# Decoder layer with two routed stages: a fifth gather buffer, other places for record writes, column reads and late routing

## The chip, the cores and the metric

The program runs on one core of a Trainium2 chip. Its metric is device time in microseconds (us) per execution; lower is better. The core has TensorE (PE in the profile), VectorE (DVE), ScalarE (ACT), GpSimd (POOL) and SyncE (SP), each with its own queue of instructions in a fixed order, and 16 DMA engines that they share. Engines wait for each other through semaphores.

## The reference

One decoder layer on 4 x 512 tokens of width 512, in float32: a gated linear recurrence, a stage that picks one of four experts by token number, and a stage that picks two of eight experts by logits.

```python
x = x + _L0_attn_ref(_layernorm(x))          # project i, f, g; scan gate*o + i_in; project out
x = x + _L0_xattn_ref(_layernorm(x), token_ids, ctx, ctx, ctx)
#   expert_ids = minimum(tid // (VOCAB // E), E - 1); y = (silu(h Wg) * (h Wu)) Wd, E = 4
x = x + _L0_ffn_ref(_layernorm(x), gate_w, fc1_w, fc1_b, fc2_w, fc2_b, alpha)
#   probs = softmax(x @ gate_w); top_k 2 of 8; share normed, times alpha[e]
#   y_e = gelu(x fc1_w[e] + fc1_b[e]) fc2_w[e] + fc2_b[e]; out = sum of share_e * y_e
```

## The kernel before, in words

Every product of two float matrices is done in three passes of a high and a low half (`three`, lines 700 to 702), so most matrix work stands at L700 to L702 whatever stage it is of.

**Stage one** (to about 216 us of the span) projects, scans and projects back, four batches in a row.

**Stage two** works on 19 blocks of 128 tokens (`NB2`), each of one expert. Block j is gathered from DRAM by an indirect DMA on POOL (`gather2`, L565, tile x_rows, 4 KB a row: the normed row and its residual), turned on TensorE (`turn_in2`, L865), multiplied (`z2`), gated, turned and multiplied again (`out2`), and VectorE adds the residual out of the gathered rows (`x2`, L1603). POOL scatters the sum (`scatter_x2`, L581), and takes a root (`root3`, L572 and L574) for the norm that ScalarE writes (L1180, tile x_norm). SP stores that normed block (L449). TensorE turns it (`turn_x3`, L857) for the logits. There are four buffers for gathered rows, taken in turn, so `gather2(j)` waits until x2 of block j - 4 is done. In the same steps ScalarE and VectorE split sixteen expert matrices into halves (L1138 and L1594); SP loads one matrix a step.

**Routing** of stage three runs beside stage two, in five groups of blocks (`GROUPS`, 3, 3, 3, 5 and 5 blocks). For each VectorE makes the two choices (`first_choice`, `second_choice`), TensorE ranks them (`ranks3`, L818 to L822, tile mask_both), VectorE makes places and shares (`places`, `shares`; shares waits for `second_exp` on POOL, L589), and POOL writes one record (slot, row, share) per choice and block into a table in DRAM (`place`, L599, 128 rows of 12 bytes each). `PLACES2` and `PLACES3` say in which step of stage two and three POOL writes which: step: (group, first, count). From the first three groups (9 blocks, 18 records) the early list is made, 11 blocks of stage three; from all of them the late list (`late_list`), 28 blocks. SP then reads the table's columns into SBUF (`read_columns`, L456 and L457), in parts that `COLUMNS` bounds, each with a semaphore of its own.

**Stage three** works on 39 blocks (`NB3`). Block j is gathered (`gather3`, L647, tile x_rows in the trace too), turned, multiplied (`z3`), copied by VectorE (hidden_pre, L1824), turned, run through Gelu on ScalarE (L1199, L1205), split (`low_hidden3`, L1838, tile hidden_T), multiplied (`out3`), given its bias and share (`biased_y3`, L1831 and L1834, tile y_rows) and added to the output rows by an indirect DMA with add (`add3`, L656). Each add waits for the one before to land. VectorE has two buffers for y.

The order on each engine is the order of the code, and it decides who is queued behind whom. POOL's step j of stage two is:

```python
gather2(j + 3)                  # then second_exp, if j in EXPS2
if j == 18: gather3(2)
scatter_x2(j - 1); root3(j - 1)
if j == 17: gather3(0); gather3(1)
if j in PLACES2: place(*PLACES2[j])
```

and its step j of stage three: `gather3(j + 3)`, at j = 3 `second_exp(4)`, the records of `PLACES3`, `add3(j - 1)`. A gather that is the first of a part waits for all columns of that part. VectorE's step j of stage three is `hidden3(j)`, `low_x3(j + 1)`, `first_bias(j + 1)`, `low_hidden3(j)`, `biased_y3(j - 1)`, and then in steps 1 to 4 the routing of the last group. SP reads the first columns in step 16, when the 18 early records have landed, and the next in step 17, with the store of a normed block between.

## Time and profile before

| | us |
|---|---|
| median of 3 runs | 670.61 |
| lowest, highest | 667.25, 672.06 |
| the profiled execution | 669.94 |
| its span in the profile | 668.2 |
| TensorE busy in the span | 589.4 (88%) |
| VectorE, ScalarE, POOL busy | 443.1, 339.5, 256.3 |
| mean granted clock of TensorE | 0.965 |

Times in the profile are microseconds from the start of the span. An instruction's row says when it started, how long it took, its engine and line, what it wrote out of what, and in brackets how long the engine was idle before it and what ended that. "issue" there means that the profile shows nothing that it waited for; it can be a wait for a DMA's landing. The granted clock is 1.00 at 2.4 GHz and 0.50 at 1.2 GHz. For a DMA that POOL issues, the row's time is that of the issue; when it lands is shown apart.

### The profile page before, as it was taken

To read this page: it belongs to the slowest core of one execution; us is meant where nothing else is said; L and a number is where in the kernel's file an instruction comes from. 1 tells how busy PE (TensorE), PEld (TensorE's weight loads), DVE (VectorE), ACT (ScalarE), POOL (GpSimd) and SP (SyncE) were. 2 spreads that over 40 slices of the span, in tenths; PEclk is the share of its full clock that TensorE was granted. 3 is DMA by queue.
4 is the path that set the end of the run, shared out by engine and by line. 5 is a ranking of instruction groups with operands and counts; after the bars stand their busy time and mean duration, and the time that the engine had idled before them with its cause. 6 is when DMAs were issued, how large, how long until landed. Compare 5 with 4: busy or idle time off the path is not lost.

```text
span 668.2 us, 10530 instructions
## 1 busy us (share of the span) xinstructions
PE 589.4 (88%) x3073; PEld 379.4 (57%) x3073; DVE 443.1 (66%) x875; ACT 339.5 (51%) x543; POOL 256.3 (38%) x255
## 2 busy tenths in 40 slices
PE   2986999899899799997989859889999999999981
PEld 2764877787778646664545525445455555555530
DVE  6787588778789567788658834655456556655540
ACT  2755656756655257675555515344444454444430
POOL 3011102201102225478575647465444444344421
PEclk9999999899899799999889979999999999999996
DMA  8964544854303756889898336767655544454432
GB/s 298 322 229 157 198 164 165 299 189 183 127 0 127 265 188 228 280 285 204 237 216 243 111 117 111 140 131 115 134 97 94 93 80 84 93 95 82 81 46 31
DMA packets 57077, 105.91 MB, mean 159 GB/s; under 512 B 11968, under 2 KB 12096, under 8 KB 57024
## 3 DMA queue, kind: packets, MB, share of 16 engines
q1 hardware_dynamic: 35424, 55.10, 27.1%
q0 software_dynamic: 14208, 35.46, 24.2%
q10 hardware_dynamic: 7392, 14.68, 5.9%
q8 instruction: 29, 0.48, 0.3%
q14 instruction: 24, 0.20, 0.1%
HBM read 75.60 MB, written 29.62 MB: 157 GB/s over the span
## 4 chain that ended last, share of the span: by engine, by line
PE 42%; DVE 17%; DMA 16%; issue 8%; POOL 7%; ACT 6%; SPq 2%; POOLq 0%; DVEq 0%; ACTq 0%
PE bank L700 12%; PE bank L701 12%; PE bank L702 12%; DMA out_rows<-x_rows,row_of_slot 10%; PE bank L857 5%; DMA out_rows<-y_rows,slot_row_of_block 3%; DVE scan_state L1264 3%; DMA slots_dram<-slot_row_of_choice,place_of_choice 2%; DVE scan_state L1267 2%; DVE scan_input L1258 2%; DVE scan_state L1271 2%; DVE scan_input L1255 2%; ACT sigmoid_o L1081 2%; POOL x_rows L565 1%; DVE mixed_T L1274 1%
## 5 line engine op out<-in xcount | busy, mean ns | idle before, releaser
L656 POOL DMA_INDIRECT out_rows<-y_rows,slot_row_of_block x39 | 62.0, 1589 | 115.6 <-PE bank L857 59.7
L1838 DVE SCALAR_TENSOR_TENSOR hidden_T<-hidden,scales_i,hidden_T 128x512 f16<-128x512 f32 x39 | 29.3, 751 | 92.6 <-ACT hidden_T L1205 92.6
L1199 ACT ACTIVATE hidden<-bank,fc_bias_of_block,undo 128x128 f32<-128x128 f32 x156 | 58.7, 456 | 50.1 <-PE bank L857 50.1
L700 PE MATMUL bank<-x_norm_T,attn_w 128*128 128x512 f32 x192 | 76.7, 400 | 7.0 <-ACT g_squared L1089 4.3
L701 PE MATMUL bank<-x_norm_T,attn_w 128*128 128x512 f32 x192 | 75.3, 392 | 0.0
L702 PE MATMUL bank<-x_norm_T,attn_w 128*128 128x512 f32 x192 | 75.3, 392 | 0.0
L1146 ACT ACTIVATE x_T<-bank 128x512 f16<-128x512 f32 x39 | 23.3, 597 | 82.8 <-PE bank L857 82.8
L700 PE MATMUL bank<-expert_w,hidden_T 128*128 x156 | 59.7, 383 | 2.8 <-DVE y_rows L1831 2.7
L700 PE MATMUL bank<-expert_w,x_T 128*128 x156 | 59.6, 382 | 0.7 <-DVE x_T L1626 0.6
L702 PE MATMUL bank<-expert_w,hidden_T 128*128 x156 | 59.9, 384 | 0.0
L701 PE MATMUL bank<-expert_w,hidden_T 128*128 x156 | 59.8, 384 | 0.0
L701 PE MATMUL bank<-expert_w,x_T 128*128 x156 | 59.6, 382 | 0.0
L702 PE MATMUL bank<-expert_w,x_T 128*128 x156 | 59.4, 381 | 0.0
L551 POOL TENSOR_TENSOR ctx_stage<-ctx_stage,g_squared 128x512 f32<-128x512 f32 x12 | 15.9, 1321 | 113.2 <-ACT g_squared L1089 113.2
L647 POOL DMA_INDIRECT x_rows<-x_rows_dram,slot_row_of_block x39 | 40.9, 1049 | 21.9 <-issue 11.7
L599 POOL DMA_INDIRECT slots_dram<-slot_row_of_choice,place_of_choice x38 | 41.1, 1081 | 14.0 <-issue 13.1
L700 PEld LDWEIGHTS bank<-x_norm_T,attn_w 128*128 128x128 f32 x192 | 36.4, 190 | 17.5 <-ACT g_squared L1089 6.8
L702 PEld LDWEIGHTS bank<-x_norm_T,attn_w 128*128 128x128 f32 x192 | 36.4, 189 | 7.9
L701 PEld LDWEIGHTS bank<-x_norm_T,attn_w 128*128 128x128 f32 x192 | 36.5, 190 | 7.2
L565 POOL DMA_INDIRECT x_rows<-x_rows_dram,row_of_slot x19 | 22.4, 1180 | 32.3 <-DVE x_rows L1603 20.1
L1626 DVE SCALAR_TENSOR_TENSOR x_T<-bank,x_T 128x512 f16<-128x512 f32 x39 | 26.9, 691 | 10.7 <-ACT x_T L1146 7.1
L581 POOL DMA_INDIRECT out_rows<-x_rows,row_of_slot x19 | 24.6, 1296 | 20.8 <-issue 18.1
(281 smaller groups left out, 1403.4 us busy)
## 6 DMA issues: line engine op xcount, KB each, us to landing
to_measure<-in_expert_w ACTq DMA_DIRECT2D x14, 1024.0 KB, 5.5
raw<-in_expert_w SPq DMA_DIRECT2D x10, 1024.0 KB, 8.6
x_rows_dram<-x_norm SPq DMA_DIRECT2D x27, 256.0 KB, 2.2
ctx_stage<-in_expert_w SPq DMA_DIRECT2D x6, 1024.0 KB, 7.9
attn_raw<-in_ctxT SPq DMA_DIRECT2D x4, 1024.0 KB, 12.9
x_residual<-in_x SPq DMA_DIRECT2D x16, 256.0 KB, 4.2
x_rows_dram<-x_residual SPq DMA_DIRECT2D x16, 256.0 KB, 3.7
x_norm<-in_x SPq DMA_DIRECT2D x3, 1024.0 KB, 7.2
```

What stands on the lines that cost most here:

```text
L565: pool.indirect_dma_start(out=x1g[:, j % 4, :], out_offset=None, in_=rows, in_offset=bass.IndirectOffsetOnAxis(ap=row2[:, j:j + 1], axis=0 ...
L581: pool.indirect_dma_start(out=out, out_offset=bass.IndirectOffsetOnAxis(ap=row2[:, j:j + 1], axis=0), in_=x2b[:, j % 2, :], in_offset=None ...
L599: pool.indirect_dma_start(out=table, out_offset=bass.IndirectOffsetOnAxis(ap=place_i[:, k, t:t + 1], axis=0), in_=vals[:, k, t, :], in_off ...
L647: pool.indirect_dma_start(out=xg[j % 4][:, :], out_offset=None, in_=rows, in_offset=bass.IndirectOffsetOnAxis(ap=cols[:, j, 0:1], axis=0), ...
L656: pool.indirect_dma_start(out=out, out_offset=bass.IndirectOffsetOnAxis(ap=cols[:, j, 1:2], axis=0), in_=yb[:, j % 2, :], in_offset=None, ...
L700: pe.matmul(dst, lhs_lo, rhs[0], start=(n == 0), stop=False)
L701: pe.matmul(dst, lhs_hi, rhs[0], start=False, stop=False)
L702: return pe.matmul(dst, lhs_hi, rhs[1], start=False, stop=last)
L857: last = pe.transpose(dst[:, c * P:(c + 1) * P], src[:, c * P:(c + 1) * P], ident[:, :])
L1199: act.activation(hg[:, part], ps_ht[:, part], ACT.Gelu, bias=b1j[:, j % 2, c:c + 1], scale=undo[:, 0:1]).then_inc(hg_done, 1)
L1626: dve.scalar_tensor_tensor(xgT[:, 1, :], ps_xt[:, :], X_SCALE, xgT[:, 0, :], ALU.mult, ALU.subtract).then_inc(xgT_lo, 1)
L1838: dve.scalar_tensor_tensor(hgT[:, 1, :], hg[:, :], h_scale, hgT[:, 0, :], ALU.mult, ALU.subtract).then_inc(hgT_lo, 1)
```

## The change

It has four parts.

1. A fifth buffer for the rows gathered in stage two, x_rows_more. It lies where matrix 12 comes later and where stage one had mixed_T. `ROWS2` says which buffer each block takes: blocks 4 and 9 the fifth, blocks 0 to 13 come round after five blocks, blocks 14 to 18 after four. POOL waits for stage one's last projection before the first use, ScalarE waits before matrix 12 for the x2 of the last.
2. The records of groups 0 and 1 are written two per step in steps 8 to 13, not three per step in steps 8, 9, 11 and 12. Those of the last group are written as 2, 3, 3, 2 in steps 3 to 6 of stage three, not as 4, 3, 3 in steps 4 to 6.
3. The first part of the columns has three columns, not two.
4. The routing of the last group on VectorE stands ahead of `low_hidden3` in its step, not behind `biased_y3`, and `late_list` is cut in two, `late_ends` in step 4 and the rest in step 5.

```diff
-COLUMNS = (0, 2, EARLY3, EARLY3 + 3, EARLY3 + 8, NB3)
+COLUMNS = (0, 3, EARLY3, EARLY3 + 3, EARLY3 + 8, NB3)
+ROWS2 = (2, 3, 0, 1, 4, 2, 3, 0, 1, 4, 2, 3, 0, 1, 2, 3, 0, 1, 2)
...
+    x1g_more = nc.alloc_sbuf_tensor_at("x1_rows_more", [P, 2 * D], f32, offset=REG_A + 12 * 8192)
+
+    def x1g(j):
+
+        return x1g4[:, ROWS2[j], :] if ROWS2[j] < 4 else x1g_more[:, :]
+
+    def earlier_rows(j):
+
+        return [i for i in range(j) if ROWS2[i] == ROWS2[j]]
...
-                wait(pool, x2_done, j - 3)
+                if j == ROWS2.index(4):
+                    pool.wait_ge(y_done, T16)
+                wait(pool, x2_done, 1 + max(earlier_rows(j), default=-1))
...
-            PLACES2 = {8: (0, 0, 3), 9: (0, 3, 3), 11: (1, 0, 3), 12: (1, 3, 3), 14: (2, 0, 3), 15: (2, 3, 3), 19: (3, 0, 4)}
-            PLACES3 = {0: (3, 4, 3), 1: (3, 7, 3), 4: (4, 0, 4), 5: (4, 4, 3), 6: (4, 7, 3)}
+            PLACES2 = {8: (0, 0, 2), 9: (0, 2, 2), 10: (0, 4, 2), 11: (1, 0, 2), 12: (1, 2, 2), 13: (1, 4, 2),
+                       14: (2, 0, 3), 15: (2, 3, 3), 19: (3, 0, 4)}
+            PLACES3 = {0: (3, 4, 3), 1: (3, 7, 3), 3: (4, 0, 2), 4: (4, 2, 3), 5: (4, 5, 3), 6: (4, 8, 2)}
...
                 act.wait_ge(wraw_in[m % 3], 16 * (m // 3 + 1))
+                if m == 12:
+                    act.wait_ge(x2_done, NB2 - ROWS2[::-1].index(4))
...
-                if j < NB3:
-                    low_hidden3(j)
-                if j - 1 in COLUMNS and j <= NB3:
-                    part = COLUMNS.index(j - 1)
-                    dve.wait_ge(cols_in[part], 16 * (COLUMNS[part + 1] - COLUMNS[part]))
-                if j >= 1:
-                    biased_y3(j - 1)
                 if j == 1:
                     first_choice(4)
                 if j == 2:
...
                     places(4)
                     shares(4)
                 if j == 4:
+                    late_ends()
+                if j == 5:
                     late_list()
+                if j < NB3:
+                    low_hidden3(j)
+                if j - 1 in COLUMNS and j <= NB3:
+                    part = COLUMNS.index(j - 1)
+                    dve.wait_ge(cols_in[part], 16 * (COLUMNS[part + 1] - COLUMNS[part]))
+                if j >= 1:
+                    biased_y3(j - 1)
```

What this does to the order on the engines is shown at three places. The first is POOL's queue in stage two, from the records at the end of step 9 to the scatter of step 11; x_rows<-x_rows_dram is a gather, slots_dram<- a record write, out_rows<- a scatter. Before:

```order
L599 DMA slots_dram<-slot_row_of_choice,place_of_choice 19072x3 x3
L565 DMA x_rows<-x_rows_dram,row_of_slot_91 128x1024
L589 TENSOR_TENSOR second_exp<-euler,best_logits 128x3
L581 DMA out_rows<-x_rows,row_of_slot_91 2176x512
L572 TENSOR_TENSOR rstd_132<-var_eps_131,minus_half 128x1
L574 TENSOR_TENSOR minus_mean_rstd_134<-rstd_132,minus_mean_133 128x1
L565 DMA x_rows<-x_rows_dram,row_of_slot_91 128x1024
L581 DMA out_rows<-x_rows,row_of_slot_91 2176x512
```

and after the change:

```order
L614 DMA slots_dram<-slot_row_of_choice,place_of_choice 19072x3 x2
L580 DMA x_rows<-x_rows_dram,row_of_slot_91 128x1024
L604 TENSOR_TENSOR second_exp<-euler,best_logits 128x3
L596 DMA out_rows<-x_rows,row_of_slot_91 2176x512
L587 TENSOR_TENSOR rstd_132<-var_eps_131,minus_half 128x1
L589 TENSOR_TENSOR minus_mean_rstd_134<-rstd_132,minus_mean_133 128x1
L614 DMA slots_dram<-slot_row_of_choice,place_of_choice 19072x3 x2
L580 DMA x_rows<-x_rows_dram,row_of_slot_91 128x1024
L596 DMA out_rows<-x_rows,row_of_slot_91 2176x512
```

Two records stand ahead of the first gather instead of three, and two new ones ahead of the second.

The second place is POOL's queue at the first gathers of stage three (steps 17 and 18 of stage two), with the semaphores that each waits for. Before:

```order
L647 DMA x_rows_188<-x_rows_dram,slot_row_of_block 128x512 [waits x2_done,x3_stored1,cols_in0,x3_stored0]
L647 DMA x_rows_189<-x_rows_dram,slot_row_of_block 128x512 [waits x2_done]
L589 TENSOR_TENSOR second_exp<-euler,best_logits 128x5 [waits shares_done,second_done]
L647 DMA x_rows_190<-x_rows_dram,slot_row_of_block 128x512 [waits x2_done,x3_stored1,cols_in1,x3_stored0]
L581 DMA out_rows<-x_rows,row_of_slot_91 2176x512 [waits x2_done,x2_stored]
L572 TENSOR_TENSOR rstd_132<-var_eps_131,minus_half 128x1 [waits x3_done,var3]
L574 TENSOR_TENSOR minus_mean_rstd_134<-rstd_132,minus_mean_133 128x1 [waits root3_done]
```

and after:

```order
L663 DMA x_rows_189<-x_rows_dram,slot_row_of_block 128x512 [waits x2_done,x3_stored1,cols_in0,x3_stored0]
L663 DMA x_rows_190<-x_rows_dram,slot_row_of_block 128x512 [waits x2_done]
L604 TENSOR_TENSOR second_exp<-euler,best_logits 128x5 [waits shares_done,second_done]
L663 DMA x_rows_191<-x_rows_dram,slot_row_of_block 128x512 [waits x2_done]
L596 DMA out_rows<-x_rows,row_of_slot_91 2176x512 [waits x2_done,x2_stored]
L587 TENSOR_TENSOR rstd_132<-var_eps_131,minus_half 128x1 [waits x3_done,var3]
L589 TENSOR_TENSOR minus_mean_rstd_134<-rstd_132,minus_mean_133 128x1 [waits root3_done]
```

The wait for cols_in1 has left the third gather, which stands ahead of a scatter and a root; the order is the same.

The third place is VectorE's queue in step 3 of stage three, from the copy of the bias on. The operations from terms_of_choices to slot_row_of_choice are places and shares, hidden_T is low_hidden3, y_rows is biased_y3. Before:

```order
L1819 COPY fc_bias_of_block<-fc_bias_columns 128x4
L1838 SCALAR_TENSOR_TENSOR hidden_T<-hidden_160,scales_i,hidden_T 128x512
L1831 SCALAR_TENSOR_TENSOR y_rows<-bank,undo,early_bias_194 128x512
L1834 TENSOR_SCALAR y_rows<-y_rows,slot_row_of_block 128x512
L1684 TENSOR_TENSOR terms_of_choices<-bank,masks_of_choices 128x80
L1687 TENSOR_REDUCE rank_of_choice<-terms_of_choices 128x10
L1692 SCALAR_TENSOR_TENSOR rank_of_choice<-expert_of_choice,rank_of_choice 128x10
L1695 TENSOR_TENSOR place_of_choice<-rank_of_choice,place_if_not_real 128x2x5
L1702 TENSOR_TENSOR terms_of_choices<-masks_of_choices,alpha_rows 128x80
L1704 TENSOR_REDUCE alpha_of_choice<-terms_of_choices 128x10
L1706 TENSOR_SCALAR share_of_choice<-second_exp 128x5
L1707 RECIPROCAL share_of_choice<-share_of_choice 128x5
```

and after:

```order
L1841 COPY fc_bias_of_block<-fc_bias_columns 128x4
L1702 TENSOR_TENSOR terms_of_choices<-bank,masks_of_choices 128x80
L1705 TENSOR_REDUCE rank_of_choice<-terms_of_choices 128x10
L1710 SCALAR_TENSOR_TENSOR rank_of_choice<-expert_of_choice,rank_of_choice 128x10
L1713 TENSOR_TENSOR place_of_choice<-rank_of_choice,place_if_not_real 128x2x5
L1720 TENSOR_TENSOR terms_of_choices<-masks_of_choices,alpha_rows 128x80
L1722 TENSOR_REDUCE alpha_of_choice<-terms_of_choices 128x10
L1724 TENSOR_SCALAR share_of_choice<-second_exp 128x5
L1725 RECIPROCAL share_of_choice<-share_of_choice 128x5
L1726 TENSOR_TENSOR share_of_choice<-second_exp,share_of_choice 128x5
L1727 TENSOR_TENSOR slot_row_of_choice<-share_of_choice,alpha_of_choice 128x2x5
L1860 SCALAR_TENSOR_TENSOR hidden_T<-hidden_160,scales_i,hidden_T 128x512
```

Places and shares have moved ahead of hidden_T and y_rows; the same was done in the steps around it.

## Rows read from the trace of the kernel before

**Rows 1.** Busy us by stretch: from:to, length, each engine, granted clock, DMA, GB/s.
```profile
306.00:400.00 94.00, 75.89 (x458) 44.74 (x459) 63.27 (x151) 47.16 (x55) 60.78 (x62) 0.93 0.70 184
400.00:480.00 80.00, 70.75 (x388) 38.98 (x387) 43.28 (x102) 34.03 (x70) 47.51 (x42) 1.00 0.68 129
480.00:640.00 160.00, 160.00 (x849) 86.80 (x847) 93.43 (x160) 74.77 (x160) 68.17 (x52) 1.00 0.48 88
```

**Rows 2.** TensorE's waits, 270 to 480 us: us, times, longest.
```profile
PE bank L865 <- DMA x_rows<-x_rows_dram,row_of_slot: 9.6, 4, 4.7
PE bank L857 <- ACT x_norm L1180: 6.5, 3, 5.4
PE bank L857 <- DVE hidden_pre L1824: 4.5, 2, 3.1
PE bank L857 <- DMA x_rows<-x_rows_dram,slot_row_of_block: 3.3, 2, 1.7
PE bank L818 <- DVE mask_both L1674: 3.3, 5, 1.9
```

**Rows 3.** Order of time, POOL: start, us, instruction, idle before it and what ended it.
```profile
296.12 1.03 POOL L565 DMA_INDIRECT x_rows<-x_rows_dram,row_of_slot  x1 [1.41 <-DMA out_rows<-x_rows,row_of_slot]
...
306.08 0.97 POOL L599 DMA_INDIRECT slots_dram<-slot_row_of_choice,place_of_choice  x1 [0.31 <-issue]
307.36 2.88 POOL L565 DMA_INDIRECT x_rows<-x_rows_dram,row_of_slot  x1 [0.30 <-issue]
...
324.99 1.04 POOL L565 DMA_INDIRECT x_rows<-x_rows_dram,row_of_slot  x1 [2.44 <-DVE x_rows L1603]
329.00 2.90 POOL L581 DMA_INDIRECT out_rows<-x_rows,row_of_slot  x1 [2.96 <-issue]
...
352.21 1.04 POOL L565 DMA_INDIRECT x_rows<-x_rows_dram,row_of_slot  x1 [0.85 <-DVE x_rows L1603]
357.08 1.97 POOL L581 DMA_INDIRECT out_rows<-x_rows,row_of_slot  x1 [3.83 <-issue]
...
364.41 1.00 POOL L565 DMA_INDIRECT x_rows<-x_rows_dram,row_of_slot  x1 [0.31 <-issue]
```

**Rows 4.** Order of time, VectorE.
```profile
307.01 2.34 DVE L1594 SCALAR_TENSOR_TENSOR expert_w<-raw,scale_of_matrix,expert_w 128x2048 f16<-128x2048 f32 x1
```

**Rows 5.** From issue to landing: the gathers of L565, then the records of L599.
```profile
DMA to landing us min/median/max: 4.1/7.7/11.3
...
DMA to landing us min/median/max: 3.3/6.0/11.5
```

**Rows 6.** Order of time: SP, POOL, ScalarE, 378 to 397 us.
```profile
378.76 1.49 SPq L457 DMA_DIRECT2D slot_row_of_block<-slots_dram  x2
...
381.47 9.41 SPq L457 DMA_DIRECT2D slot_row_of_block<-slots_dram  x9
...
382.42 2.35 POOL L647 DMA_INDIRECT x_rows<-x_rows_dram,slot_row_of_block  x1 [0.76 <-issue]
...
393.07 1.01 POOL L647 DMA_INDIRECT x_rows<-x_rows_dram,slot_row_of_block  x1 [5.80 <-DMA x_rows_dram<-x_norm]
394.38 1.00 POOL L581 DMA_INDIRECT out_rows<-x_rows,row_of_slot  x1 [0.30 <-issue]
...
396.30 0.81 ACT L1180 ACTIVATE x_norm<-x_rows,minus_mean_rstd,rstd 128x512 f32<-128x512 f32 x1 [7.39 <-POOL minus_mean_rstd L574]
```

**Rows 7.** Order of time: POOL, VectorE, TensorE, 424 to 441 us.
```profile
424.43 1.61 POOL L656 DMA_INDIRECT out_rows<-y_rows,slot_row_of_block  x1 [4.56 <-DMA out_rows<-y_rows,slot_row_of_block]
...
427.36 1.22 POOL L589 TENSOR_TENSOR second_exp<-euler,best_logits 128x5 f32<-128x5 f32 x1
...
440.12 1.66 POOL L656 DMA_INDIRECT out_rows<-y_rows,slot_row_of_block  x1 [0.31 <-issue]
...
429.02 0.75 DVE L1838 SCALAR_TENSOR_TENSOR hidden_T<-hidden,scales_i,hidden_T 128x512 f16<-128x512 f32 x1 [2.47 <-ACT hidden_T L1205]
...
430.85 0.38 PE L700 MATMUL bank<-expert_w,hidden_T 128*128 x1
```

22 lines of the change are left out of this document (13 added, 9 removed).

## The prediction

> **What bounds the kernel now.** I read busy time by stretch first, then whom TensorE waited for, then POOL, SP and VectorE in order of time around those waits. By stretch [rows 1] TensorE is busy for all of 160.00 us from 480 to 640 us, at the full clock, and nothing in the change can shorten that. From 306 to 400 us it is busy for 75.89 of 94 us, so 18.1 us idle, and the mean granted clock is 0.93: 7% of 94 us, 6.6 us of work, are lost to the half clock (1.2 instead of 2.4 GHz). From 400 to 480 us it is idle for 9.25 us, at the full clock. About 34 us are to be had in all, and the change works on just these two stretches.
>
> The waits of TensorE between 270 and 480 us name them [rows 2]. 9.6 us, in four waits, are for rows gathered for the second stage (x_rows). 6.5 us, one wait of them 5.4, are for the normed block that ScalarE writes (L1180). 3.3 us are for rows gathered for the third stage. 3.3 us are for mask_both (one of 1.9) and 4.5 us for the copy hidden_pre (3.1 and 1.4): in both VectorE is late because it worked on routing. I spread the clock loss of 6.6 us over four idle stretches, 1.65 each: two at the gathers, one at the 5.4 us wait, and one, which I leave, at the first gather of stage three.
>
> **Part A: fifth buffer, and records two per step.** In stage two POOL issues, per block, a gather, a scatter of x2 rows, two small operations, and in some steps three record writes. I measure a POOL step from gather start to gather start [rows 3]. From 296.12 to 364.41 there are seven steps, 68.3 us. Of these the first, with three records, is 11.2 us, and the last, with three, 12.2. One record write is 1.28 us (306.08 to 307.36), and a gather behind three of them is that much later.
>
> What the new order takes away and adds. Blocks 8, 9, 11 and 12 lose one record write each: 4 x 1.3 = -5.2. Blocks 10 and 13 get two each, with the 0.6 us of waiting that precedes a group: 2 x 3.2 = +6.4. Behind these two blocks the gathers stood waiting for x2_done, 2.44 us (324.99) and 0.85 us (352.21); the records now fill that time: -3.3. The scatters behind those gathers (329.00, 357.08) waited 2.96 and 3.83 us for the landing of the scatter before; as POOL comes 3.2 us later to them, 2.96 and 3.2 of it are absorbed: -6.2. The sum is -8.3 us over the seven steps.
>
> The fifth buffer itself I cost at nothing. Only the gathers up to block 13 ask for an older x2 by it; for the last five the buffer comes round after four blocks as before. Of those it helps, the gather of 296.12 stood waiting 1.41 us, the next two came behind records and waited for no x2, and the earlier ones are not among those that TensorE waited for. A start 1.4 us sooner at 296.12 is taken up by the scatter behind it, which waits for a landing. If it is not taken up, A gains 1.4.
>
> Against the -8.3 stands POOL's contention with VectorE. While VectorE ran its 2.34 us weights operation at 307.01 [rows 4], the gather issue at 307.36 took 2.88 us instead of 1.0 [rows 3]. POOL's issues get new places against these operations; I take one meeting more in every fifth of them, which is 2.3 us: six blocks, one issue of each, at 1.9 us, is 11.4, and a fifth of that 2.3. That leaves **A = -6.0**. TensorE takes it one for one, since its turn of the last gathered block waits for the gather of 364.41. Bounds: nothing, if the records in the queue hold up a gather's landing whatever their order (a record takes 3.3 to 11.5 us to land, a gather 4.1 to 11.3) [rows 5]; and 12.9, the 9.6 us and two clock losses.
>
> The Trainium skill (SBUF — State Buffer, "Who interferes with whom") speaks against moving gathers ahead: a VectorE instruction with two SBUF inputs, as this weights operation is, blocks a GpSimd instruction that reads SBUF. The trace agrees for the gather of 307.36, 2.88 us against 1.0. If all six gathers behind blocks 8 to 13 met it in full, 6 x 1.9 = 11.4 us would eat A. It does not show at 324.99 and 352.21, so I hold to 2.3.
>
> Two new waits cost nothing. The wait for y_done lies ahead of the gather in POOL's block 1, whose row is used three blocks later. ScalarE's wait ahead of matrix 12 asks in block 14 for an x2 of block 9; behind it would stand the matrix and the silu of the next block.
>
> **Part B: three columns in the first part.** SP reads two columns (378.76), stores a block, then reads nine (381.47, 9.41 us) [rows 6]. The third gather of stage three waits for all nine and is issued at 393.07, 5.80 us late. Behind it in POOL's queue stands the scatter of 394.38, behind that root and shift, then ScalarE's norm at 396.30, and so TensorE's 5.4 us [rows 2]. With the third column in the first part this gather has no wait of its own. The first gather (382.42) comes later by one column, 9.41 / 9 = 1.05 us, and TensorE's wait for it grows as much. The third gather comes at 393.07 - 5.80 + 1.05 = 388.3, 4.75 us earlier, and so does the norm, at 391.55 instead of 396.30, done at 392.4. TensorE had ended its work 5.4 us before the norm's end, at 391.7, and ends it now at 392.8. So its start moves from 397.1 to 392.8, 4.3 us, and with the idle stretch goes one clock loss, 1.65: **B = -5.9**. Bounds: -4.3 without the clock, -7.0 if the third column costs nothing.
>
> **Part C: routing beside Gelu, late records in other steps.** In each step of stage three VectorE waits about 2.5 us for ScalarE's Gelu and copy (L1838) [rows 7]. In front of low_hidden3, the routing lies in that wait, and each piece is shorter than it: the second choice held TensorE up for 1.9 us, the whole late_list for 3.1, and that one is cut in two. This can remove 1.9 + 1.4 + 3.1 us. The last late record comes in a group of two instead of three, so the columns behind it come sooner: up to 1.6 of the stage-three gather waits. That is 8.0 us [rows 2].
>
> Two things take of it. First, shares needs exp_done, and POOL issues second_exp at 427.36, behind the add of 424.43, which waited 4.56 us for the landing of the add before; it ends at 428.6 [rows 7]. Before, VectorE asked after low_hidden3 (429.02) and two more operations. Now it asks before, and that step itself begins 1.9 us sooner, while POOL's adds keep their pace. VectorE ends shares about 1.2 us behind second_exp, at 429.8, where low_hidden3 could have run at 429.0 - 1.9 = 427.1: 2.7 us late. TensorE's slack is from its end, 429.77, to 430.85, 1.1 us, so it waits 1.6 us, and about 0.8 for the hidden_pre behind it: +2.4. Queued behind it are low_hidden3, the biased y and the next hidden_pre. Second, with TensorE faster, the chain of adds catches it: from 424.43 to 440.12 two adds are 7.8 us apart, with records between, against steps of about 6, and VectorE may be only two adds ahead. I let that and the late columns give back half of the 5.6 left, 2.6 us, rounded down for the one record fewer. **C = -8.0 + 2.4 + 2.6 = -3.0**. Bounds: -8.0, and +1.0 if both waits cost near twice as much.
>
> **Sum.** -6.0 - 5.9 - 3.0 = -14.9 us. The profiled execution took 669.94 us (span 668.2); the median of the runs shown is 670.61, 0.7 above it and within their spread of 5 us. 669.9 - 14.9 = 655.0 us, 2.2% faster.
>
> **Rivals.**
> *The gather waits go altogether* (A = -12.9). For it: half of the 9.6 us is one wait behind one gather [rows 2]. Against it: POOL has as many instructions as before. 669.9 - 12.9 - 5.9 - 3.0 = 648.1. Chance 0.18.
> *POOL stays as late as it was* (A = 0): the records are as many, and issues that meet the weights operation are stretched like the one of 2.88 us. 669.9 - 8.9 = 661.0. Chance 0.17. The skill's rule above would bring this about.
> *Only the column edit works* (A = C = 0), so most of the change does not do what it says: exp_done and the adds eat C. For it: POOL's 4.56 us ahead of an add. Against it: the 3.1 us wait has its cause on VectorE alone. 664.0. Chance 0.11.
> *Slower*: a POOL step with two records lasts as long as one with three. Six steps of L and one of 12.2 us then stand against 68.3. The kernel is slower once 6 L + 12.2 - 68.3 exceeds the 8.9 of B and C, L over 10.8, and by 1% from L = 12.0. The steps with three are 11.2 and 12.2 and hold 1.3 more. At L = 12.1 it takes 677.5 us. Chance 0.04.
> *My forecast*: 0.50, by itself 651 to 659.
>
> **The numbers.** 1% is 6.7 us, about what a measurement of this kernel can tell. Faster by more (under 663.9): forecast and the first two rivals, less 0.02 for their edges, 0.83. Within 1%: the third and those edges, 0.13. Slower: 0.04. The range, 646 to 665, takes in all but the slow rival; of the bounds it leaves out that all three parts give their most, 669.9 - 12.9 - 7.0 - 8.0 = 642.
>
> **What would show it.** A: gathers of blocks 11 to 18 spread over some 62 us instead of 68.3, TensorE's waits for x_rows at about half of 9.6 us, fewer half-clock stretches. If gather issues of 2 us and more become common, the second rival. B: no wait for columns at the third stage-three gather, and TensorE's wait for the norm under 1.5 us. C: mask_both and the 3.1 us wait gone, but VectorE idle some 3 us at share_of_choice (L1724 now) for POOL. I would be wrong if TensorE waits some us for y_rows, which says that the adds bind, or for the first stage-three gather well over 3 us.

## The result and the profile after

| | before | changed |
|---|---|---|
| median, us (10 runs each) | 669.43 | 664.91 |
| lowest, highest | 667.25, 673.34 | 661.08, 666.91 |
| ratio | | 0.9913 (0.9887 to 0.9939) |
| the profiled execution | 669.94 | 661.26 |
| its span | 668.2 | 659.5 |

The kernel is 0.9% faster, 5.8 us by the ratio, where 2.2% (14.9 us) was forecast. Two further comparisons gave 0.9851 (0.9801 to 0.9902) and 0.9917 (0.9865 to 0.9969). Here and below a median is of all executions and a ratio leaves out those more than 1.5% above the fastest of their kernel, so the two can give different gains. The profiled execution is among the three fastest of the ten, so its gain of 8.7 us overstates the kernel's; a table below sets it beside other executions.

Busy time by stretch of the changed kernel (from:to, length, PE, PEld, DVE, ACT, POOL, granted clock, DMA share, GB/s), to be held against [rows 1]:

```profile
306.00:400.00 94.00, 76.93 (x469) 44.62 (x468) 61.43 (x150) 49.51 (x61) 60.17 (x66) 0.96 0.74 181
400.00:480.00 80.00, 73.29 (x397) 39.71 (x396) 47.19 (x107) 33.21 (x73) 44.71 (x39) 1.00 0.65 123
480.00:640.00 160.00, 157.53 (x829) 84.53 (x827) 89.78 (x156) 73.90 (x158) 69.53 (x51) 1.00 0.50 87
```

TensorE gains 1.0 us of work and 0.03 of clock between 306 and 400, and 2.5 us between 400 and 480. Little of the 34 us that were to be had is gone. Whom it waited for, 270 to 480 us, against [rows 2]:

```profile
PE bank L881 <- DMA x_rows<-x_rows_dram,row_of_slot: 9.1, 4, 3.5
PE bank L873 <- ACT x_norm L1198: 5.6, 5, 2.8
PE bank L873 <- DMA x_rows<-x_rows_dram,slot_row_of_block: 4.2, 4, 1.7
PE bank L716 <- DVE y_rows L1853: 3.6, 1, 3.6
```

The waits for stage two's rows are as long as before (9.1 against 9.6). The one wait of 5.4 us for the norm is gone, but five others sum to 5.6, the longest 2.83 us. hidden_pre (4.5 us) and the mask_both of 1.9 are gone, and y_rows, 3.6 us in one piece, is new.

The column edit did on GpSimd what was forecast. The changed kernel's POOL, in order of time (start, us, instruction, idle before it):

```profile
380.75 2.98 POOL L663 DMA_INDIRECT x_rows<-x_rows_dram,slot_row_of_block  x1 [2.06 <-DMA slot_row_of_block<-slots_dram]
...
386.42 1.02 POOL L663 DMA_INDIRECT x_rows<-x_rows_dram,slot_row_of_block  x1 [0.19 <-issue]
387.74 1.00 POOL L596 DMA_INDIRECT out_rows<-x_rows,row_of_slot  x1 [0.30 <-issue]
...
417.94 1.60 POOL L672 DMA_INDIRECT out_rows<-y_rows,slot_row_of_block  x1 [5.11 <-DMA out_rows<-y_rows,slot_row_of_block]
...
420.86 1.22 POOL L604 TENSOR_TENSOR second_exp<-euler,best_logits 128x5 f32<-128x5 f32 x1
```

The third gather (386.42) has no wait of its own; in [rows 6] it had 5.80. The last two rows show the new wait: second_exp behind an add that stood 5.11 us for a landing. VectorE and TensorE behind it:

```profile
422.18 0.17 DVE L1724 TENSOR_SCALAR share_of_choice<-second_exp 128x5 f32<-128x5 f32 x1 [4.45 <-POOL second_exp L604]
```
```profile
424.56 0.39 PE L716 MATMUL bank<-expert_w,hidden_T 128*128 x1 [3.61 <-DVE y_rows L1853]
```

In stage two the waits on POOL moved. What POOL waited for from 296 to 366 us, before and then changed ("issue" ahead of out_rows is the wait for the landing of the scatter before):

```profile
POOL out_rows L581 <- issue: 10.0, 8, 3.8
...
POOL x_rows L565 <- DVE x_rows L1603: 3.3, 2, 2.4
```
```profile
POOL out_rows L596 <- issue: 12.4, 7, 9.0
...
POOL out_rows L596 <- DMA out_rows<-x_rows,row_of_slot: 4.0, 1, 4.0
```

The waits for x2 (3.3) are gone, as forecast. The scatters wait 16.4 us (12.4 and 4.0) instead of 10.0, where the sum had them lose 6.2. The longest of these waits is also where TensorE's 2.83 us for a norm come from, since the root for the norm stands behind the scatter in POOL's queue:

```profile
338.94 0.98 POOL L596 DMA_INDIRECT out_rows<-x_rows,row_of_slot  x1 [8.97 <-issue]
...
341.71 0.66 PE L873 MATMUL bank<-ident,x_norm 128*128 128x128 f32 x4 [2.83 <-ACT x_norm L1198]
```

### The profile page after: what moved, and what is told of

Its sections match the earlier page's. It is cut to its first block and busy times, and to the rows that moved or that the text cites. A ratio compares the mean times of both kernels' runs of the same rounds, so it can differ in the third digit from the quotient of the medians.

```text
span 659.5 us, 10534 instructions
## 1 busy us (share of the span) xinstructions
PE 586.4 (89%) x3073; PEld 375.6 (57%) x3073; DVE 441.5 (67%) x875; ACT 339.4 (51%) x543; POOL 254.2 (39%) x255
## 5 line engine op out<-in xcount | busy, mean ns | idle before, releaser
L672 POOL DMA_INDIRECT out_rows<-y_rows,slot_row_of_block x39 | 64.3, 1650 | 114.2 <-issue 54.4
L1860 DVE SCALAR_TENSOR_TENSOR hidden_T<-hidden,scales_i,hidden_T 128x512 f16<-128x512 f32 x39 | 29.3, 751 | 82.1 <-ACT hidden_T L1223 82.0
L716 PE MATMUL bank<-x_norm_T,attn_w 128*128 128x512 f32 x192 | 76.7, 399 | 6.4 <-ACT g_squared L1105 4.6
L717 PE MATMUL bank<-x_norm_T,attn_w 128*128 128x512 f32 x192 | 75.5, 393 | 0.0
L1164 ACT ACTIVATE x_T<-bank 128x512 f16<-128x512 f32 x39 | 23.3, 597 | 82.6 <-PE bank L873 82.6
L663 POOL DMA_INDIRECT x_rows<-x_rows_dram,slot_row_of_block x39 | 41.4, 1062 | 13.8 <-issue 11.8
L716 PEld LDWEIGHTS bank<-x_norm_T,attn_w 128*128 128x128 f32 x192 | 36.4, 190 | 17.2 <-ACT g_squared L1105 7.0
L614 POOL DMA_INDIRECT slots_dram<-slot_row_of_choice,place_of_choice x38 | 37.4, 985 | 15.3 <-issue 13.1
L596 POOL DMA_INDIRECT out_rows<-x_rows,row_of_slot x19 | 21.9, 1152 | 47.9 <-DMA out_rows<-x_rows,row_of_slot 18.6
L1046 ACT ACTIVATE to_measure<-to_measure 128x2048 f32<-128x2048 f32 x16 | 30.7, 1922 | 0.9 <-ACT to_measure L1033 0.5
## 6 DMA issues: line engine op xcount, KB each, us to landing
attn_raw<-in_ctxT SPq DMA_DIRECT2D x4, 1024.0 KB, 13.7
```

What stands on the lines that cost most here:

```text
L596: pool.indirect_dma_start(out=out, out_offset=bass.IndirectOffsetOnAxis(ap=row2[:, j:j + 1], axis=0), in_=x2b[:, j % 2, :], in_offset=None ...
L614: pool.indirect_dma_start(out=table, out_offset=bass.IndirectOffsetOnAxis(ap=place_i[:, k, t:t + 1], axis=0), in_=vals[:, k, t, :], in_off ...
L663: pool.indirect_dma_start(out=xg[j % 4][:, :], out_offset=None, in_=rows, in_offset=bass.IndirectOffsetOnAxis(ap=cols[:, j, 0:1], axis=0), ...
L672: pool.indirect_dma_start(out=out, out_offset=bass.IndirectOffsetOnAxis(ap=cols[:, j, 1:2], axis=0), in_=yb[:, j % 2, :], in_offset=None, ...
L716: pe.matmul(dst, lhs_lo, rhs[0], start=(n == 0), stop=False)
L717: pe.matmul(dst, lhs_hi, rhs[0], start=False, stop=False)
```

## Four stretches, by which all executions are compared

The starts of four instructions cut the span, the same ones in every kernel. For before they are TensorE's ranking of group 1 and its turn of the last normed block but two:

```profile
305.93 0.19 PE L818 MATMUL bank<-tokens_so_far,ones_bf 128*128 128x32 bf16 x1 [0.42 <-DVE mask_both L1674]
...
384.80 0.65 PE L857 MATMUL bank<-ident,x_norm 128*128 128x128 f32 x4 [0.59 <-ACT x_norm L1180]
```

and the first, the fourteenth and the last low_hidden3 on VectorE:

```profile
408.19 0.75 DVE L1838 SCALAR_TENSOR_TENSOR hidden_T<-hidden,scales_i,hidden_T 128x512 f16<-128x512 f32 x1 [2.66 <-ACT hidden_T L1205]
...
496.30 0.75 DVE L1838 SCALAR_TENSOR_TENSOR hidden_T<-hidden,scales_i,hidden_T 128x512 f16<-128x512 f32 x1 [2.47 <-ACT hidden_T L1205]
...
647.49 0.75 DVE L1838 SCALAR_TENSOR_TENSOR hidden_T<-hidden,scales_i,hidden_T 128x512 f16<-128x512 f32 x1 [3.37 <-ACT hidden_T L1205]
```

The stretches are **lead-in** (to the first of them), **stage two**, **crossing**, and **first 13 steps**. Then 25 steps take 151.2 us (6.05 a step) in 15 of the 18 executions and 151.6 to 151.9 in three. In us:

| kernel | lead-in | stage two | crossing | first 13 steps | last low_hidden3 at |
|---|---|---|---|---|---|
| before | 305.9 | 78.9 | 23.4 | 88.1 | 647.5 |
| changed, three executions | 302.3, 302.8, 302.5 | 82.1, 75.6, 82.6 | 15.7, 17.9, 14.4 | 87.6, 88.6, 91.3 | 638.9, 636.1, 642.3 |
| e1 columns alone, two | 304.9, 302.0 | 79.5, 80.6 | 18.0, 18.8 | 93.3, 92.6 | 646.8, 646.0 |
| e2 records of stage two alone | 302.4 | 76.7 | 23.9 | 90.4 | 644.7 |
| e3 fifth buffer alone, two | 302.3, 304.4 | 83.0, 77.0 | 21.5, 23.8 | 87.7, 87.1 | 645.7, 643.5 |
| e4 routing alone | 304.5 | 79.7 | 24.0 | 87.3 | 646.8 |
| e5 changed, second_exp early | 303.6 | 76.7 | 16.1 | 86.2 | 633.8 |
| e8 as e5, four buffers, two | 302.4, 304.8 | 74.8, 75.5 | 18.9, 16.1 | 86.5, 84.3 | 633.8, 631.8 |
| e9 before, loads halved | 303.5 | 76.4 | 23.7 | 87.6 | 642.4 |
| e11 as e8, five x3 buffers | 302.1 | 75.9 | 17.2 | 93.0 | 639.4 |
| e12 before, 12 early records out | 302.1 | 66.3 | 23.7 | 92.5 | 635.7 |
| e13 as e8, 20 late records out | 305.8 | 81.4 | 15.7 | 79.8 | 633.9 |
| e14 changed, four buffers | 302.5 | 80.2 | 18.0 | 89.7 | 642.3 |

The lead-in tells how to read the 8.7 us of the profiled pair: 3.6 of them are there, and e1, one kernel, has 304.9 in one execution and 302.0 in the other. That part is chance. It also shows the scatter of stage two: one and the same kernel took 82.1, 75.6 and 82.6 us.

## The experiments

### The parts one by one

Each is the kernel before with one part of the change. e1 is one line:

```diff
-COLUMNS = (0, 2, EARLY3, EARLY3 + 3, EARLY3 + 8, NB3)
+COLUMNS = (0, 3, EARLY3, EARLY3 + 3, EARLY3 + 8, NB3)
```

> Only the first part of the columns has three columns instead of two; all else is as before. Landing theory (the order of records on GpSimd gains nothing in stage two; the time there hangs on how long GpSimd's transfers take to land beside SyncE's 1 MB matrix loads; so nearly all of the measured 5.8 us is the column edit): 4.5 to 7 us faster than before, and the wait of TensorE for the normed block of 5.4 us is under 1.5. Rival, order theory (two records per step do give about 6 us, and the profiled execution of the changed kernel only met one long landing by chance): then little of the 5.8 us is left for the columns, 0 to 2 us faster.

Measured: 665.28 us against 670.12, ratio 0.9898 (0.9843 to 0.9953). In its profile the long wait for the norm is gone. So most of the result is this line, as the landing theory had it; the order theory had left 0 to 2 us for it. But its stretch "first 13 steps" is 5 us longer than before's. The profiled execution is the slowest of the six, and this loss is looked at again below.

e2 is the line of PLACES2:

```diff
-            PLACES2 = {8: (0, 0, 3), 9: (0, 3, 3), 11: (1, 0, 3), 12: (1, 3, 3), 14: (2, 0, 3), 15: (2, 3, 3), 19: (3, 0, 4)}
+            PLACES2 = {8: (0, 0, 2), 9: (0, 2, 2), 10: (0, 4, 2), 11: (1, 0, 2), 12: (1, 2, 2), 13: (1, 4, 2),
+                       14: (2, 0, 3), 15: (2, 3, 3), 19: (3, 0, 4)}
```

> Only the records of groups 0 and 1 are written two per step in steps 8 to 13 instead of three in steps 8, 9, 11 and 12; four buffers. Landing theory: within 2 us of before, and again a scatter that waits some us for the landing of the one before it. Order theory: 4 to 6 us faster, and the gathers of blocks 11 to 18 spread over 62 us instead of 68.3.

Measured: 667.89 against 670.12, ratio 0.9976 (0.9939 to 1.0012), an interval that includes 1, no change. That lies between the two theories. Stage two is 2.2 us shorter, about a third of the forecast 6.0, and the gathers of blocks 11 to 18 spread over 67.0 us (292.61 to 359.60), not 62. The scatters of blocks 9 to 13 show why, before and then in e2:

```profile
320.64 1.03 POOL L581 DMA_INDIRECT out_rows<-x_rows,row_of_slot  x1 [0.23 <-issue]
...
339.55 0.99 POOL L581 DMA_INDIRECT out_rows<-x_rows,row_of_slot  x1 [0.30 <-issue]
...
349.46 1.02 POOL L581 DMA_INDIRECT out_rows<-x_rows,row_of_slot  x1 [0.18 <-issue]
```
```profile
316.38 1.03 POOL L581 DMA_INDIRECT out_rows<-x_rows,row_of_slot  x1 [1.76 <-issue]
...
323.36 0.99 POOL L581 DMA_INDIRECT out_rows<-x_rows,row_of_slot  x1 [0.88 <-issue]
...
333.94 0.99 POOL L581 DMA_INDIRECT out_rows<-x_rows,row_of_slot  x1 [2.84 <-issue]
...
343.94 1.02 POOL L581 DMA_INDIRECT out_rows<-x_rows,row_of_slot  x1 [1.83 <-issue]
...
351.95 2.29 POOL L581 DMA_INDIRECT out_rows<-x_rows,row_of_slot  x1 [1.91 <-issue]
```

The two waits that the prediction named (329.00 and 357.08 in [rows 3], 2.96 and 3.83 us) fell to 0.88 and 1.91. The three others, each behind a group that has one record fewer now, rose from 0.7 us together to 6.4.

e3 is the fifth buffer with ROWS2 and its two waits, and nothing else. It ran twice:

> Only the fifth buffer for gathered rows, records, columns and routing as before. Both theories: within 1.5 us of before, since only the gather of 296 us stood waiting for an older block. A third theory, that the earlier gathers are what makes the landings longer, expects 2 us slower or more, with gathers or scatters that land in over 12 us.

> The fifth buffer alone, once more on another chip. The first time it was 3.0 us slower by the medians, with an interval that just touched no change, and a scatter issued at 302 us landed in 16.6 us. If the earlier gather is what holds that scatter up, it again lands in over 13 us (9 to 12 in the kernels with four buffers), and the kernel is 1 to 4 us slower. If it was chance: no scatter over 12 us, and the time within 1.5 us of before.

Measured: 673.14 against 670.12 (ratio 1.0030, 0.9997 to 1.0063), and on another chip 670.71 against 670.22 (1.0000, 0.9972 to 1.0028). The scatter of block 8, issued at 302.5 us, landed in 16.6. In the second profile it was issued at 304.4; its landing is not recorded, but the start of the next scatter puts it at some 14.9 us. In before the longest landing of any of the 19 was 9.3. In all complete kernels with four buffers the scatter of block 8 took at most 13.0 us (9.3 in before, 12.0 in e4, which has the same stage two); with five it took over 13 us in four executions of six (13.5 to 16.6). So the early gather goes with such landings, but not each time, and it brought a loss only once. It does not settle the cost by itself (e14 does).

e4 is the routing ahead of low_hidden3, late_ends, and the new PLACES3:

```diff
+                if j == 5:
                     late_list()
+                if j < NB3:
+                    low_hidden3(j)
```

> Only the routing of the last group ahead of low_hidden3 (with the late list in two pieces) and its records as 2, 3, 3, 2; four buffers, records of stage two and columns as before. If the wait of VectorE for second_exp takes most of the gain, as in the profile of the changed kernel (3.6 us at TensorE and 2.6 more at the gathers behind it): 0 to 2 us faster, with one TensorE wait of 2 to 4 us for y_rows in step 3. If that wait was an accident of the time at which stage three began: 3 to 6 us faster and no such wait.

Measured: 669.70 against 670.12, ratio 0.9982 (0.9949 to 1.0014), and one TensorE wait of 2.80 us for y_rows in step 3. The wait is no accident. In the first 13 steps 6.4 us of waits for hidden_pre and mask_both are gone; this wait takes back 2.8 of them, longer waits for gathered rows 1.1, and TensorE's busy time is 1.7 us longer (81.85 against 80.11, at a granted clock of 0.98 against 1.00).

### The changed kernel again, and the new wait taken away

> The changed kernel once more, on the chip of the three runs below, for a second profiled execution. If the long landing of a scatter (15.7 us, with 9.0 us of waiting on GpSimd behind it) was chance, it is gone and TensorE reaches the first block of stage three about 3 us sooner after 302 us than in the first profile. If it comes with the kernel, one scatter or gather of stage two again lands in over 12 us. The time: 5 to 7 us under before in both cases.

Measured: 660.84 against 670.33, ratio 0.9851 (0.9801 to 0.9902), faster than the 5 to 7 us expected. Stage two took 75.6 us, 6.5 less than in the first profile of the same program. Yet a gather (300.17 us) landed in 13.7 us, and the scatter of block 8 (301.48) in some 15.3 by the start of the next one, which waited 8.24 us. So the long landing came again and the long stage two did not: one long landing does not set the stage's length.

e5 moves one operation, to where POOL stood idle 5.11 us ahead of the add:

```diff
-                if j == 3:
+                if j == 2:
                     second_exp(4)
```

> The changed kernel, with second_exp of the last group in GpSimd's step 2 of stage three, behind the gather, instead of step 3, where it stood behind an add that waited 5.1 us for a landing. Theory that this wait (4.45 us on VectorE, 3.6 on TensorE) is a price of the change: TensorE's wait for y_rows is gone, and the kernel is 2 to 4 us faster than the changed kernel (8 to 10 under before). Rival, that the chain of adds takes it back: TensorE waits as much longer for the gathers of stage three, and the time stays within 1 us of the changed kernel.

Measured: 657.95 us, ratio to before 0.9835 (0.9796 to 0.9875), against 660.84 and 0.9851 of the changed kernel on the same chip: 2.9 us by the medians, with intervals that overlap. TensorE no longer waits for y_rows there. Its waits for gathered rows, 4.2 us in the changed kernel on this chip, are 1.3 longer. TensorE, 400 to 500 us, e5:

```profile
PE bank L873 <- DMA x_rows<-x_rows_dram,slot_row_of_block: 5.5, 6, 1.9
```

e8 is e5 with four buffers for stage two's rows (ROWS2 as j % 4, without the two waits). It ran twice:

> The changed kernel without the fifth buffer (four, as before) and with second_exp in step 2. From the single edits (fifth buffer alone 3.0 us slower by the medians, records alone 2.2 faster, columns alone 4.8 faster) and 2 to 4 for second_exp: 10 to 13 us under before, 2 to 3 under the kernel that differs by the fifth buffer only. Rival, that the fifth buffer's loss was a matter of that one order of records and is nothing here: the two are within 1 us.

> The version with four buffers in both stages, records two per step, three columns, new routing, second_exp in step 2: once more, on the chip of the run with five buffers in stage three, as its partner. 10 to 13 us under before; in stage two it passes from the ranking at 302 us to the last normed block but two in 74 to 77 us.

Measured: 658.13, ratio 0.9810 (0.9760 to 0.9859), and 657.53, ratio 0.9802 (0.9764 to 0.9839). That is 12.7 and 13.3 us under before, more than the changed kernel gained in any comparison; with e11, which has the same ratio, it is the fastest complete kernel here. Beside e5 on the same chip it is level (658.13 and 657.95), so its rival holds: the fifth buffer is neither gain nor loss there.

### What holds stage two: loads or records

e9 halves what SyncE's matrix loads move from matrix 9 on:

```diff
-                    sp.dma_start(raw_of[j % 3][:, :, :], matrix(j)).then_inc(wraw_in[j % 3], 16)
+                    part = C // 2 if j >= 9 else C
+                    sp.dma_start(raw_of[j % 3][:, 0:part, :], matrix(j)[:, 0:part, :]).then_inc(wraw_in[j % 3], 16)
```

> The kernel before, but from matrix 9 on (issued from 304 us) SyncE loads only the first half of each expert matrix, 512 KB; the other half of the buffer keeps older data, so stage three works with wrong weights; every instruction but these loads is as before. Landing theory (stage two's gathers and scatters land late because the DMA engines are filled by these loads): TensorE's waits for x_rows between 306 and 400 us fall from 9.6 to under 4 us, the scatters land in under 7 us, and the kernel is 5 to 10 us faster. Order theory (GpSimd's instructions are what is late): under 3 us faster, and the waits stay above 7 us.

Measured: 667.12 against 670.33, ratio 0.9969 (0.9938 to 0.9999). TensorE's waits for gathered rows, 300 to 380 us, before and then e9:

```profile
PE bank L865 <- DMA x_rows<-x_rows_dram,row_of_slot: 9.6, 4, 4.7
```
```profile
PE bank L866 <- DMA x_rows<-x_rows_dram,row_of_slot: 8.0, 5, 3.0
```

The longest landing of a scatter fell from 9.3 to 7.9 us, and most of the waits stayed. All three figures of the landing theory, formed on the first comparison of the traces, are missed. Half of these loads is worth 2.5 us of stage two in this pair of profiles, 3.2 us of the whole by the medians and 2.1 by the ratio.

e12 takes away the 12 records of groups 0 and 1:

```diff
-            PLACES2 = {8: (0, 0, 3), 9: (0, 3, 3), 11: (1, 0, 3), 12: (1, 3, 3), 14: (2, 0, 3), 15: (2, 3, 3), 19: (3, 0, 4)}
+            PLACES2 = {14: (2, 0, 3), 15: (2, 3, 3), 19: (3, 0, 4)}
```

> The kernel before without the 12 record writes of groups 0 and 1 (the records themselves are left out, so the first blocks of stage three work on wrong rows). Records theory (what makes gathers and scatters of stage two late is the number of records on GpSimd's queue, wherever they stand): TensorE's waits for x_rows between 306 and 345 us, 7.5 us before, fall under 2, the scatters there land in under 7 us, and stage two is 5 to 8 us shorter. If the waits stay above 5 us, it is the gathers and scatters themselves with the loads beside them, and the records are innocent.

Measured: 659.44 against 670.22, ratio 0.9817 (0.9767 to 0.9867); stage two 66.3 us, 12.6 shorter than in before's profile and 10.7 shorter than in e3's on the same chip (77.0). All that TensorE waited for from 300 to 345 us:

```profile
PE bank L818 <- DVE mask_both L1674: 0.8, 2, 0.4
```

and stage two as a whole, before and then e12 (columns as in [rows 1]):

```profile
305.93:384.80 78.87, 67.85 (x429) 40.60 (x430) 57.49 (x130) 45.22 (x52) 54.05 (x53) 0.96 0.76 197
```
```profile
302.06:368.39 66.33, 63.97 (x429) 39.60 (x429) 57.38 (x130) 44.41 (x52) 43.60 (x42) 1.00 0.74 234
```

One wait for a gathered block is left, 1.25 us at 355.96, with all matrix loads in place and scatters still landing in up to 8.7 us. Of the 12.6 us, 8.4 are waits for gathered rows (9.6 to 1.2) and 3.9 are TensorE's busy time (67.85 to 63.97), which runs at the full clock now. So the records are what holds it. How they do it, this run does not part: 12 records of 1.28 us are 15.4 us of GpSimd, but they are also transfers, and the gathers from 299 us on landed in 4.7 to 8.4 us, where those of before from 307 us on took 7.7 to 11.3.

### What holds the first steps of stage three

e11 gives stage three's gathers one step more of lead (a fifth x3_rows buffer, `gather3(j + 4)` in step j, blocks 11 and 12 in step 8):

```diff
-                if j + 3 < NB3:
-                    gather3(j + 3)
+                for k in ((3, 4) if j == 0 else () if j == 7 else (11, 12) if j == 8 else (j + 4,)):
+                    if k < NB3:
+                        gather3(k)
```

> The four-buffer version with second_exp in step 2, and in addition five buffers for the gathered rows of stage three, so that a gather is issued four steps ahead of its block instead of three (blocks 11 and 12 both in step 8). In the first 13 steps of stage three TensorE loses 7.9 us there against 6.05 us a step, 5.0 of them waiting for gathered rows. If the gathers are late only because they stand behind adds that wait for a landing, one step more of lead takes most of that: 2 to 4 us faster than the version with four. If the chain of adds itself is slower than TensorE (6.6 to 7 us an add against 6.05), the wait comes back a few steps later or as a wait for y_rows: within 1.5 us of the version with four.

Measured: 660.12 against e8's 657.53 on the same chip, ratios 0.9800 and 0.9802: nothing gained, as the second of the two expectations had it. TensorE, 400 to 500 us, e11:

```profile
PE bank L715 <- DVE y_rows L1850: 9.8, 6, 4.3
PE bank L872 <- DMA x_rows<-x_rows_dram,slot_row_of_block: 0.7, 2, 0.4
```

The gathers come in time now, and the lateness shows as waits for y, whose buffers come free only when an add has landed. POOL's queue as a whole was late, not the gathers' place in it.

e13 is e8 without the 20 records of groups 3 and 4:

```diff
-                       14: (2, 0, 3), 15: (2, 3, 3), 19: (3, 0, 4)}
-            PLACES3 = {0: (3, 4, 3), 1: (3, 7, 3), 3: (4, 0, 2), 4: (4, 2, 3), 5: (4, 5, 3), 6: (4, 8, 2)}
+                       14: (2, 0, 3), 15: (2, 3, 3)}
+            PLACES3 = {}
```

> The four-buffer version with second_exp in step 2, without the 20 record writes of the last two groups (left out, with the wait for their landing, so most blocks of stage three work on wrong rows). From the first to the fourteenth low_hidden3 it takes 84.2 and 86.5 us with them, of which 78.7 are 13 steps of 6.05. Records theory: 79 to 81 us without them, the waits of TensorE for gathered rows in stage three under 1 us, and the kernel 4 to 7 us faster than the version with the records. Adds theory (each add waits for the landing of the one before, whatever else is queued): 83 us or more, the waits stay, and the gain is under 2 us.

Measured: 655.68 against 673.0, ratio 0.9752 (0.9701 to 0.9803). Against e8 that is 0.5 to 0.6% more gain, 3 to 4 us, a little under the 4 to 7 expected, in a profile whose stage two was long (81.4 us). The first 13 steps take 79.8 us, 1.1 more than 13 x 6.05, and from 400 to 500 us TensorE waits for no gather and no y:

```profile
PE bank L713 <- DVE x_T L1639: 0.6, 1, 0.6
PE bank L713 <- issue: 0.5, 1, 0.5
```

So the adds theory falls. 20 late records are worth 4.5 to 6.7 us (84.3 and 86.5 less 79.8). They and the adds stand in one queue, and a queue of gathers and adds alone keeps up with TensorE.

### The fifth buffer, and the columns, once more

> The changed kernel with four buffers for the rows of stage two, all its other edits kept. If the fifth buffer costs what its first run showed: 2 to 4 us faster than the changed kernel on this chip. If it costs nothing on the whole, as the pair with second_exp in step 2 said (658.1 against 658.0): within 1 us of it. In either case no scatter of stage two lands in over 13 us and stage two takes 74 to 77 us.

> The changed kernel, as the partner of the run without the fifth buffer, and a third profiled execution. Two lengths of stage two have been seen with the fifth buffer, 76 and 82 to 83 us. Either one again (75 to 77, or 81 to 84) says that this is a matter of chance in each execution; a length between them, that it is not two cases but a spread. The time: 5 to 10 us under before.

Measured on one chip, where before took 673.0: 666.83 without the fifth buffer, ratio 0.9896 (0.9838 to 0.9953), and 667.17 with it, 0.9917 (0.9865 to 0.9969). Level. Stage two took 80.2 and 82.6 us, so the long length is no mark of the fifth buffer, and e13 on this chip had 81.4 with four. The expectation of 74 to 77 us missed; the longest landing with four buffers, 13.0 us, is at the edge of what was expected. All three executions of the new order on this chip are at 80 and above, and the six on the three chips used before it (e2, e5, e8 twice, e11 and the changed kernel) at 74.8 to 76.7, so the length may go with the chip. But the first profile of the changed kernel, on a chip that is not recorded, has 82.1, and the old order on this last chip, e1 again, has 80.6 where four profiles elsewhere had 77.0 to 79.7 and one 83.0. What makes stage two long or short in the new order stays open. Stretched gather issues do not: the execution with 82.6 us has none of 2 us or more.

> The column edit alone, again. The first time 4.8 us faster by the medians, but in its profiled execution (669.1, the slowest of six) 5.9 us won at the first block of stage three were 0.2 by the seventh, between waits of TensorE for mask_both and hidden_pre and a gather. If that loss is a rule, it is seen again, and the time is 3 to 6 us under before at best; if it was that execution alone, the gain at the seventh block is over 4 us.

Measured: 668.15 against 673.0, ratio 0.9952 (0.9908 to 0.9997). The crossing is again 5 us shorter and the first 13 steps again 4.5 longer, this time with no half clock in them. Of 6.8 us by which the first low_hidden3 came sooner (401.4 against 408.2), 2.2 are left at the fourteenth. TensorE in this run, 400 to 500 us:

```profile
PE bank L857 <- DMA x_rows<-x_rows_dram,slot_row_of_block: 5.5, 6, 1.5
PE bank L857 <- DVE hidden_pre L1824: 4.3, 2, 2.9
PE bank L818 <- DVE mask_both L1674: 1.9, 1, 1.9
```

VectorE's two causes are as in [rows 2]; the waits for gathers, 1.6 us in before there, came on top. But the loss is not the same in both profiles of e1. The first 13 steps, for before, e1, e1 again and e12 (columns as in [rows 1]):

```profile
408.19:496.30 88.11, 80.11 (x435) 43.74 (x434) 49.98 (x114) 37.21 (x79) 49.06 (x41) 1.00 0.65 123
```
```profile
402.31:495.66 93.35, 84.13 (x437) 44.99 (x435) 50.58 (x113) 37.20 (x79) 48.80 (x41) 0.96 0.65 116
```
```profile
401.41:494.05 92.64, 80.95 (x432) 42.88 (x433) 50.47 (x113) 37.21 (x79) 47.45 (x41) 1.00 0.67 116
```
```profile
392.06:484.55 92.49, 84.17 (x435) 44.64 (x434) 51.14 (x114) 37.16 (x79) 45.52 (x39) 0.96 0.63 116
```

In the first profile of e1 TensorE waits 9.2 us against before's 8.0, and 4.0 us are longer busy time at the half clock (84.13 against 80.11). In the second it waits 11.7 us and loses 0.8 to busy time. So a loss of this size came twice, and only once by waits. e12 warns against more: its first low_hidden3 is 16.1 us sooner than before's and its fourteenth 11.8, but it waits no longer for it (8.2 against 8.0 us, 1.8 of them for gathered rows); the 4.1 us are busy time again. Reaching stage three sooner does not by itself bring waits. With three columns it is the crossing that is shorter, while the records of the last groups are still to be written. That this makes the gathers behind them late is likely, since e13, without these records, has no such waits; it is not shown by itself.

## Why the prediction was wrong, step by step

**Where TensorE waits, and that these two stretches are all there is: right.** The last 25 steps are the same to 0.7 us in all executions. Also right is how much stage two has to give: the bound of 12.9 us, 9.6 of waits and two clock losses of 1.65, is what e12 gained (12.6, of them 8.4 and 3.9).

**Part A, forecast -6.0, measured some -2 at most.** The old order has a stage two of 79.8 us on the mean of six executions (before, e1 twice, e3 twice, e4), the new one of 78.2 on the mean of ten, so -1.6. Single executions lie at 77.0 to 83.0 and 74.8 to 82.6. Chip by chip the new order is 2.9 us shorter (e2 beside e1 and e4), 1.3 (e8 and e11 beside e3), 0.8 longer on the last one and 3.2 longer in the first pair; and the interval of e2's ratio includes 1. So even the sign is not safe.

The step that failed is the term "4 x 1.3 = -5.2", by which each group of three records cut to two is a gain of 1.3 us. The four kernels with four buffers in the old order (before, e1 twice, e4) and the six in the new one (e2, e8 twice, e11, e13, e14) show it. Behind three of these four groups POOL comes sooner to a scatter that waits for the landing of the one before. The waits ahead of those three, of blocks 9, 11 and 12, rose from 1.3 us together to 5.1 on the means, and 3.8 us are just three records of 1.28. That the records taken away turned into waiting is inferred from this match; no run moves one group alone. The absorbed waits were a little over-sized as well: ahead of the scatters of blocks 10 and 13 they fell from 8.1 us together to 3.1, by 5.0 where 6.2 was forecast. The gathers' waits for x2 went from 3.0 to nothing, 3.3 forecast. With these sizes the sum is -5.2 + 6.4 - 3.0 - 5.0 + 3.8 = -3.0 us, where it had -8.3. Measured, the gathers of blocks 11 to 18 spread over 68.8 us in the old order and 66.4 in the new, 2.4 less.

That TensorE takes this one for one was right: stage two takes 79.7 and 77.4 us in the same executions, 2.3 less. The 72.8 us of the changed kernel's first profile (289.01 to 361.77) are no fair measure, since the fifth buffer starts the first of these gathers sooner; e3, with the old order, has 73.2 and 70.8. The lower bound, nothing, was named with its reason ("if the records in the queue hold up a gather's landing whatever their order"), and the second rival had it at 0.17 ("the records are as many"). That should have been the main case: the sum followed the scatters that get a record more ahead of them, and not those that get one fewer.

**The fifth buffer, forecast nothing: right.** e14 beside the changed kernel and e5 beside e8 are level. Landings of over 13 us came with the early gather in four of its six executions, which was not foreseen and costs nothing that these runs can tell.

**Contention of POOL with VectorE's weights operation, forecast +2.3.** Gather issues of 2 us and more are two in the changed stretch (2.12 and 2.28), one of 2.88 before. The Trainium skill (SBUF — State Buffer, "Who interferes with whom") has a VectorE instruction with two SBUF inputs contend with a GpSimd instruction that reads SBUF. Single stretched issues fit that. The 11.4 us that the prediction worked out from its own rows, for all six gathers, did not come: the two issues are 2.4 us over 1.0 together. What such issues cost in total, no run shows.

**Part B, forecast -5.9.** At the crossing: right in the wait, not in the clock. The crossing is 23.3 us on the mean of before, e2, e3 twice and e4, and 18.0 and 18.8 with the columns alone, 4.9 less. TensorE's waits in it fall from 8.8 us to 3.8 and 5.0, 4.4 less where 4.3 was forecast; its busy time falls from 15.1 to 14.7 and 14.9, so with this edit alone the clock loss of 1.65 is not won back. In the changed kernel the crossing is 14.4 to 17.9, with TensorE busy for 12.4 and 12.0 us in two executions and 14.6 in one: there the clock loss goes, but not each time. TensorE's wait for the norm (0.84 us at 390.52) is under the 1.5 named. Wrong was the silent step that TensorE carries a gain from there to the end. 4.5 to 5 us go in the next 13 steps of both profiled executions of e1, once by waits and once by the clock. Its medians keep more, 4.8 us both times (6.8 and 3.2 by the ratios), so the size of that loss is rough too.

**Part C, forecast -3.0.** The waits named are gone, and the new one is where it was forecast, for the reason given. Its size was off: 2.4 us forecast, 3.6 in the first profile, 3.7, 4.2 and 4.8 in the other executions of the changed kernel and in e14, and 2.8 in e4. The add before it waited 5.11 us instead of 4.56, and the whole step on VectorE came sooner still. The give-back, 2.6 us through adds and late columns, was of the right kind. The prediction had also named a wait for y_rows as a sign of being wrong, one that says that the adds bind. It came, with an add's wait for a landing ahead of second_exp; that e5 removes it by moving second_exp alone shows that the add matters there only by what is queued behind it. As "first 13 steps" C is worth 88.1 - 87.3 = 0.8 us alone (e4), and 3.7 us beside the columns (93.0 in e1; 89.3 on the mean of the changed kernel's three and e14). By TensorE's waits alone the two are closer, 2.5 us (8.0 to 5.5) and 3.1 (10.5 to 7.4), and near the forecast; the rest is the half clock, which these executions met unevenly.

**The sum.** By stretches on these means: stage two -1.6, crossing -6.3 (23.3 to 17.0 on the mean of the 11 executions with three columns), first 13 steps +1.2 (88.1 to 89.3). Together -6.7 us where -14.9 was forecast, and 5.8 measured. The stated range, 646 to 665, just holds the median of 664.9, which is no merit of the sum. The median is 0.9 from the third rival's 664.0 ("only the column edit works", 0.11), which was right on what pays. On why it was not: part A failed by the waits in POOL's queue, and part C did take waits away.
